# Gather the input rows of a later pair between the two output scatters of a routed expert layer

**Profiler page.** How to read it: one execution, slowest core, us unless ns; L and a number is a source line. 1 busy time by engine, 2 the same in 40 slices (tenths; PEclk the granted TensorE clock), 3 DMA queues, 4 the chain that set the end, 5 groups by cost and what they waited for, 6 DMA issues and landing times. The chain is left out here.

```text
span 4085.1 us, 73164 instructions
## 1 busy us (share of the span) xinstructions
PE 3563.4 (87%) x18573; PEld 2249.5 (55%) x18574; DVE 2355.0 (58%) x8264; ACT 1443.9 (35%) x4323; POOL 1320.7 (32%) x1316
## 2 busy tenths in 40 slices
PE   6989999599998989998566899989899777888777
PEld 4657777455554657776566544345577533333333
DVE  5479999978887859999899666011422511111010
ACT  0047777388886312222677332010210000000000
POOL 0046666277773037775566300000000001111111
PEclk9989999699999999999899999999999888898888
DMA  3268888378886269997677400171000373111434
GB/s 118 79 217 293 293 293 293 127 252 291 295 295 230 74 211 317 327 323 251 238 214 215 138 0 0 47 307 52 28 9 20 116 267 104 24 24 24 134 97 124
DMA packets 186931, 690.40 MB, mean 169 GB/s; under 512 B 33164, under 2 KB 55612, under 8 KB 186436
## 3 DMA queue, kind: packets, MB, share of 16 engines
q0 software_dynamic: 104624, 484.82, 36.0%
q1 hardware_dynamic: 82004, 203.85, 14.8%
q10 hardware_dynamic: 192, 0.25, 0.0%
HBM read 922.73 MB, written 40.51 MB: 236 GB/s over the span
## 5 line engine op out<-in xcount | busy, mean ns | idle before, releaser
L635 POOL DMA_INDIRECT X<-fs,near_src x664 | 628.8, 947 | 744.5 <-POOLq L100 435.2
L699 PE MATMUL l_psZ<-X,ident 128*128 128x396 f32 (+3 forms) x2656 | 809.2, 427 | 6.2 <-DMA X<-fs,near_src 6.2
L699 PEld LDWEIGHTS l_psZ<-X,ident 128*128 128x128 f32 x2656 | 497.8, 190 | 193.3 <-DMA X<-fs,near_src 7.2
L696 PE MATMUL l_psZ<-fd,l_spread 128*128 x1328 | 451.0, 421 | 26.9 <-ACT l_spread L612 26.9
L985 PE MATMUL a_psO<-X,a_sel 128*128 128x396 f32 (+1 forms) x1328 | 458.5, 505 | 3.0 <-DVE X L939 3.0
L968 ACT ACTIVATE X<-X,L 128x99 f32<-128x99 f32 x1328 | 373.8, 364 | 85.5 <-DMA X<-fs,pair_src 83.4
L923 POOL DMA_INDIRECT X<-fs,pair_src x324 | 346.7, 1070 | 101.1 <-issue 97.5
L985 PEld LDWEIGHTS a_psO<-X,a_sel 128*128 128x128 f32 x1328 | 238.0, 190 | 223.2 <-issue 73.3
L662 DVE SCALAR_TENSOR_TENSOR l_zr<-l_psZ,l_attn 128x99 f32<-128x99 f32 x1660 | 323.9, 255 | 0.0
L669 DVE SCALAR_TENSOR_TENSOR l_zr<-l_psZ,l_attn 128x772 f32<-128x772 f32 x332 | 316.0, 952 | 0.0
L618 ACT ACTIVATE l_zr<-l_zr 128x99 f32<-128x99 f32 x996 | 270.1, 273 | 109.7 <-DVE l_zr L667 109.7
(11 more groups left out here) (510 smaller groups left out, 5458.2 us busy)
## 6 DMA issues: line engine op xcount, KB each, us to landing
ew_w<-in_L_ffn_w SPq DMA_DIRECT2D x276, 1152.0 KB
dsts<-near_rows SPq DMA_DIRECT2D x166, 128.0 KB
room<-in_L_ffn_w SPq DMA_DIRECT2D x8, 2304.0 KB
hw_w<-in_L_ffn_w SPq DMA_DIRECT2D x24, 576.0 KB
ew_b1t<-in_L_ffn_b SPq DMA_DIRECT2D x46, 288.0 KB
X<-fs,near_src POOLq DMA_INDIRECT x664, 5.3
H<-in_L_ffn_b SPq DMA_DIRECT2D x46, 192.0 KB
X<-in_x SPq DMA_DIRECT2D x2, 3456.0 KB, 38.8
```

Source lines behind the costliest of these rows:

```text
L635: nc.gpsimd.indirect_dma_start(out=g[:, n % RING, :], out_offset=None, in_=fs, in_offset=bass.IndirectOffsetOnAxis(ap=R.near_src[:, n:n + ...
L696: nc.tensor.matmul(psZ[k][:, a, 0:half], spread[:, j // 4, k, :], R.fd[:, ds(b, 1), lo:hi].squeeze(1), start=True, stop=True)
L699: last = nc.tensor.matmul(psZ[k][:, a, 0:hi - lo], R.ident[:], g[:, j, lo:hi], start=False, stop=True, skip_group_check=True)
```

**Starting point.**

| what | value |
|---|---|
| median of three runs | 4086.3 us |
| the profiled execution, its own time | 4086.9 us |
| its span | 4085.1 us |
| mean granted TensorE clock | 0.942 |
| TensorE matmuls busy over the span | 3563.4 us (87%) |
| Pool busy over the span | 1320.7 us (32%) |
| scatters into `out` (x46) | mean 1566 ns each on Pool |
| gathers of `moe_rows` (x23) | median 1015 ns each on Pool, 3.9 us to landing |
| the pairs' stretch | from about 3307 us (first `inner`) to 4075 us |
| the turns of two pairs that follow each other | 3692.77 and 3726.23 us |

**Reference program.**

```python
logits = x @ router_w + router_b
topk_probs, topk_idx = jax.lax.top_k(softmax(logits), 2)
gates[token, topk_idx] += topk_probs
for e in range(8):
    h = gelu(x @ w1[e] + b1[e])          # 768 -> 1152, exact gelu
    y = h @ w2[e] + b2[e]                # 1152 -> 768
    out = out + y * gates[:, e:e + 1]
return x_before_norm + out
```

**Change tried.** Pool issues three gathers ahead of the loop instead of two. In the loop the gather for pair i + 3 is issued right behind the first scatter of pair i, ahead of the wait for that scatter. The wait for the second scatter of a pair and the signal that its result buffer is free move behind the next pair's result; one wait for all scatters is added at the end. The number of gathers, scatters and buffers stays the same, and the two scatters of a pair still follow each other.

```diff
             gather(0)
             gather(1)
+            gather(2)
             for i in range(MP):
+                pool.wait_ge(s_scaled, i + 1)
                 if i:
+                    pool.wait_ge(s_put, 32 * i)
                     pool.sem_inc(s_landed, 1)
-                if i + 2 < MP:
-                    gather(i + 2)
-                pool.wait_ge(s_scaled, i + 1)
                 for s in range(2):
                     nc.gpsimd.indirect_dma_start(out=out, out_offset=bass.IndirectOffsetOnAxis(ap=R.slots[:, i, 2 + s:3 + s], axis=0), in_=y[i % 2], in_offset=None,
                                                  bounds_check=NODES - 1, oob_is_err=False, compute_op=ALU.add).then_inc(s_put, 16)
-                    pool.wait_ge(s_put, 32 * i + 16 * s + 16)
+                    if s == 0:
+                        if i + 3 < MP:
+                            gather(i + 3)
+                        pool.wait_ge(s_put, 32 * i + 16)
+            pool.wait_ge(s_put, 32 * MP)
```

**Outcome.** Change in run time: -4.5%.

The kernel after takes 3901.25 us, median of 8 runs (3896.3 to 3903.47), against 4085.91 us for the kernel before in the same comparison: a ratio of 0.9546, 95% interval 0.9535 to 0.9556, or 184.7 us less. The profiled execution took 3898.15 us, with a span of 3896.3 us.

The account below looks back on a forecast made before the run. The prediction took a loop through Pool's queue, two landed scatters and then the gather, to set the time in the pairs' stretch. Its sum was 4086 - 150 - 50 + 20 = 3906; it predicted 3905 us, range 3880 to 3945.

Parts of the forecast that it names:

- The first term: In the pairs' stretch, TensorE's waits for the gather go in plain pairs: 149.6 us at most, 150 in the sum.
- The second term: Outer products and turns behind the waits, partly at 1.2 GHz, get faster in some 20 pairs: an estimated 50 us.
- The third term: In the shorter period, new experts' weights and slower gathers of five or six pairs may be late: 15 to 25 us back.
- The rival: Gather's 128 rows between scatters delay both by over 10 us in nearly every pair; slower kernel, chance 0.02.

**Why the prediction was right.**

**The main cause, shown.** Before, TensorE waited in 20 of the 23 pairs of blocks, at the turn (its transposes of the gathered rows), for a gather that Pool issued only when both output scatters of an earlier pair had landed, one behind the other. The change issues that gather 1.86 instead of 11.92 us behind the start of the first scatter. TensorE turns the rows some 10 us behind that start, and by then they are there. The 20 waits, 138.4 us, are gone, and with them the slower products behind each, the turn and the outer product (by the second weights), 47.3 us. Together they are the 185.7 us by which the pairs' stretch became shorter; the medians differ by 184.7 us. A pair now takes 25.46 us instead of 33.46 in a plain pair before, and TensorE is idle for none of it.

**What decides is how many scatters must have landed before the gather goes out.** With the gather between the two scatters and the old wait for the second scatter put back, the kernel took 3898.5 us, as the one after. With the deferred wait kept and the gather moved behind the second scatter it took 3987.5 us: the gather starts 8.06 us behind the first scatter, and waits of 2.1 to 7.5 us come back, 66.4 us in all. So behind two landed scatters the kernel takes 4085.9 us, behind one 3987.5 and behind none 3901.25 or 3898.5, and the deferred wait for the second scatter adds nothing of its own. The prediction's reading, that the scatters ahead of the gather are what TensorE waits for, is shown.

**The first term, the wait, was a little too large.** The prediction took all 149.6 us that the view of waits gives in 21 times. One of these, 11.3 us, belongs to the first gather of all, ahead of the loop, which the change leaves alone: it is 11.7 us after. The term should have been 138.4 us, which the instructions in order of time show when the idle times ahead of the turns are added up.

**The second term, the clock, was right in kind, and its size came out by rounding.** The prediction took 2.1 us for each outer product behind a wait, 0.7 for each turn, and 50 us for some 20 pairs; 20 times 2.8 would be 56. Found were 47.3: 14.7 in the turns, 0.73 each, and 32.6 in the outer products, 1.6 each. The outer product that it read, of 13.75 us, was one of the longer ones; they took 13.46 on average behind a wait, and 11.83 with none. That it is the idle stretch which costs this, and not the scatters' and gathers' traffic, was tested in the old order: with 16 extra products put ahead of each turn, so that TensorE waits 0.2 to 1.6 us instead of 5 to 6 in 15 of the 20 pairs, the turn took 0.87 us there instead of 1.54 and the outer product 11.83 instead of up to 14.1, and the kernel took 4055.9 us, 29.2 us less than before. Where 5 to 7 us of idle time were left in that kernel, the outer product stayed at 13.1 to 14.0 us. The clock itself is seen around the waits: behind one of 5.63 us before the change it was granted at 0.50 through the turn and the first 3.9 us of the outer product, and at 0.98 in the next 3.4. The granted clock over the plain stretch from 3600 to 3700 us was 0.91 before, 1.00 with the filler and 1.00 after: at 0.91 part of the time is at 1.2 GHz, and 1.00 is 2.4 GHz all through. The Trainium skill, page "TensorE: Matmul & The Clock Gate", section "HAM oscillation — how this bites in real kernels", describes this pattern: a wait for data lets the clock drop, and the next group of products starts slow, each time round the loop. The traces agree: behind all 20 waits of the kernel before, of 5.2 to 11.3 us, the turn took 1.54 us and the outer product 12.6 to 14.1.

**The third term, what would come back, was wrong.** 15 to 25 us were taken off for late gathers and late weights where an expert changes. None of it came. From 3700 to 3800 us, where weights are loaded and the DMA engines move 149 GB/s, TensorE is busy 100 us of 100, and in the pair from 3827.3 to 3852.7 us, at 261 GB/s, 25.4 of 25.4. The step that failed is that a period of 25 instead of 33.5 us was taken to be short enough for the loads to show, without setting the loads of such a pair against it. One side's new weights are 7.1 MB (two matrices of 768 x 1152, 4 bytes each); at the 330 GB/s that the kernel before moved between 3250 and 3310 us they would take an estimated 21 us. The slack is small for the gathers, though: in the pair from 3715 us on the gather starts at 3717.0, lands 7.2 us later at 3724.2, and the turn begins at 3725.3; in the one from 3817 us it is 3818.9 and 7.7, against a turn at 3827.2, so 0.6 us. In a plain pair it is about 3 us.

**The sum came out near by luck, because two errors met.** The first two terms together were 14 us too large, and the third took 20 us off for nothing. The forecast was 3905 us, the time 3901.25. Each error alone would still have left it inside the stated range of 3880 to 3945.

**The rival, that the gather would hold up the scatters, didn't happen.** The second scatter starts on average 6.18 us behind the first with the gather in between, and 6.20 without. Only the gather pays, a median of 5.0 us to land in the loop instead of 3.9. The Trainium skill, page "DMA: Bandwidth & Descriptors", section "Two DMAs through the same engine are not ordered", says that within one queue of one DMA engine descriptors start in order but are pipelined. The traces are in line with it, though no run here looks at single descriptors: the gather issued 1.86 us behind the scatter's start takes 1.1 us more to land than one alone, and not a whole scatter more.

**What to carry to other kernels.**

Where one queue carries both the results of a step and the inputs of a later one, look at what each input waits for in program order: here it waited for two output transfers that it has nothing to do with. Issued ahead of the wait for the second of them it was worth 98.6 us, and ahead of the wait for the first another 86. Count an idle gap of TensorE with the slower products that follow it, here 2.4 us for a gap of 6.9 us on average, and check whether all of the waits counted in a line of the profile (here 21) lie inside the loop. Before taking off for loads that might show in a shorter period, set the bytes of one step against that period.

**What the runs showed of the hardware.**

- Short waits lower the clock sometimes. In the kernel with the gather behind the second scatter, 15 waits of TensorE lasted 2.1 to 3.1 us; behind seven of them the outer product took 13.2 to 13.5 us, and behind the other eight 11.83. Length doesn't sort them: 2.44 us was followed by a slow outer product, 2.98 by a fast one. The five waits of 4.0 us and more were all followed by slow ones. Why, isn't settled by these runs. In six of the seven the turn right behind the wait still took 0.87 us at a granted clock of 1.00, and the first 3 us of the outer product were granted 0.50 to 0.59, so the clock fell only after TensorE had resumed.
- A longer wait did not cost more. In the kernel before, the outer product took 12.7 to 13.2 us behind the five waits of 9.8 to 11.3 us, and 12.6 to 14.1 (13.6 on average) behind the 15 of 5.2 to 6.1.
- A product of f32 operands, 128x64 by 128x384, ran as two instructions: 32 products appeared as 64 and took 10.49 us, 16 as 32 and 5.33 us, 0.33 us a product at full clock.
- The scatter with an add was not slowed by a gather that was issued right behind it (6.18 us to the next scatter's start, against 6.20), and the gather took 5.0 us to land instead of 3.9. Issued behind the second scatter while that was under way, it took 4.7.
